# Two kinds of attention scores, alternating in the two halves of TensorE's rows

## The chip, the core and the metric

The kernel runs on one core of a Trainium2 chip: TensorE (PE, with its weight loads as PEld), VectorE (DVE), ScalarE (ACT), GpSimd (POOL) and SyncE (SP, which here issues nearly all DMAs), each with its own instruction stream, joined by semaphores. The metric is device microseconds (us) for one execution, the median of three runs. A second, profiled execution gives the trace, whose times are counted from the start of its span.

## What is computed

A network of two layers on x of 4 sequences of 512 tokens and 128 channels. Each half-layer adds its result to x:

```python
x = x + attention0(layernorm(x))   # 16 heads of 8 channels, causal, own k and v for each head
x = x + experts(layernorm(x))      # top 2 of 8 experts by a distance, gelu
x = x + attention1(layernorm(x))   # rotary, causal, one k and one v for all 16 heads
x = x + gated(layernorm(x))        # fp4-quantized gate, up and down products
```

The change is in the two attentions. For each head: att = softmax(q k^T / sqrt(8) with future keys masked), out = att v.

## The kernel before

**Tiling.** Attention is worked in 16 steps per layer: 4 sequences (b) times 4 groups (g) of 4 heads. Products in full precision are made from bf16 parts: q and k are each split into three bf16 terms, and six products of terms are stacked along the contraction, 6 x 8 = 48 rows (`SR`). The stacks are written to a scratch in HBM and read back per head into two tiles of 128 partitions, `stA` for the plain scores and `stB` for the turned ones. Rows past 48 hold zeros, and in `stB` three more rows hold the row maxima and ones, so that the maximum is subtracted inside the product.

**Two kinds of scores.** For a step, "S" computes plain scores (queries on partitions), 6 units (`S_UNITS`) by block of queries; each unit fills a pair of PSUM banks, two pairs in turn, and VectorE reduces it to row maxima (L828). "ST" computes the same scores turned (keys on partitions) one sequence later, 10 units (`NV`) of one bank, two banks in turn, and ScalarE raises them to powers (L715). A unit is its products (L589 for S, L613 for ST) and then one product of an identity with a mask that adds the causal mask to the diagonal blocks (L592, L616).

**The rest of a step.** "MP" on VectorE splits the maxima of a finished group into three bf16 terms (four instructions, L836 to L839); "MT" on TensorE turns them (L640), ScalarE copies them to `mrow`, and a DMA stores them for the ST of the next sequence. "PV" multiplies the powers with the values (L632, 16 f32 products, each in a strip of 32 of TensorE's columns, two records apiece), ScalarE copies the result, "OT" turns it back (L670) and VectorE divides (L847, L848). "XT", "Q", "K", "V" prepare the next sequence, "LN" and "NORM" the one after it; "ONT" and "WO" finish an earlier one. In layer 1, "QS", "QH", "KS", "KH" do the rotary part, and "V" also puts the keys together in `kA` with three VectorE instructions (L808 to L811).

**Order.** `attention_order` lists the steps of a layer by hand; each engine runs its own part of the one list in that order and waits on semaphores. Sequence number s runs from 0 to 5. With s = 0 there are only S units, with s = 1 to 3 both kinds (12 paired steps per layer), with s = 4 only ST units. "WARM" puts two 512-column products whose result nobody reads after each S unit (L621) where s = 0, in all of layer 0 and in two groups of layer 1. `network_order` merges the lists: the s = 0 of layer 1 with the last rounds of the experts, the s = 3 and 4 of layer 0 with routing, the s = 4 of layer 1 with the start of the fp4 part.

**What holds what back.** S unit n waits for the reduction of unit n - 2 (its bank pair), ST unit n for the power of unit n - 2, PV for all powers of its group, MT for MP, and the first S of a sequence in layer 1 for `kA`. TensorE takes its instructions in order, so any of these waits also holds all that is behind it.

## Time and profile before

| | us |
|---|---|
| median of three runs | 691.45 (690.47 to 691.49) |
| profiled execution | 692.83 |
| its span, first to last instruction | 691.1 |
| TensorE busy in the span | 578.2 |
| VectorE busy | 467.1 |
| ScalarE busy | 338.8 |
| mean granted TensorE clock | 0.965 |

Busy time is the union of an engine's instructions; the span is divided further by stretches below. The stretches used here: 30.3 to 65.0 us is layer 0 with S alone, 65.0 to 207.6 its twelve paired steps, 207.6 to 247.5 its ST alone; 383.3 to 436.9, 436.9 to 583.6 and 583.6 to 630.3 are the same three parts of layer 1. Between them lie the experts, and after them the fp4 part.

### The profile page before, as it was taken

To read this page: it belongs to the slowest core of one execution; us is meant where nothing else is said; L and a number is where in the kernel's file an instruction comes from. 1 tells how busy PE (TensorE), PEld (TensorE's weight loads), DVE (VectorE), ACT (ScalarE), POOL (GpSimd) and SP (SyncE) were. 2 spreads that over 40 slices of the span, in tenths; PEclk is the share of its full clock that TensorE was granted. 3 is DMA by queue.
4 is the path that set the end of the run, shared out by engine and by line. 5 is a ranking of instruction groups with operands and counts; after the bars stand their busy time and mean duration, and the time that the engine had idled before them with its cause. 6 is when DMAs were issued, how large, how long until landed. Compare 5 with 4: busy or idle time off the path is not lost.

```text
span 691.1 us, 12898 instructions
## 1 busy us (share of the span) xinstructions
PE 578.2 (84%) x4502; PEld 388.5 (56%) x4502; DVE 467.1 (68%) x1155; ACT 338.8 (49%) x654; POOL 222.5 (32%) x224
## 2 busy tenths in 40 slices
PE   3586999999888759979988799488998999897775
PEld 1344566565555337868966566254655666445544
DVE  4589787858893615765555566947876878565981
ACT  2021767667666625435535132346656666765221
POOL 6411010222234322362454025613022102234784
PEclk9999999999999988999999899979999999999987
DMA  8527787765412130122224014202103110000001
GB/s 258 138 48 185 170 231 142 157 157 104 89 38 59 40 104 25 54 76 68 75 74 113 10 32 120 66 25 88 32 25 96 37 38 27 14 14 1 15 17 30
DMA packets 51294, 53.43 MB, mean 77 GB/s; under 512 B 6975, under 2 KB 44081, under 8 KB 51201
## 3 DMA queue, kind: packets, MB, share of 16 engines
q1 hardware_dynamic: 49185, 48.42, 27.7%
q0 software_dynamic: 2048, 4.20, 2.2%
q8 instruction: 38, 0.62, 0.4%
q14 instruction: 23, 0.19, 0.1%
HBM read 33.56 MB, written 21.10 MB: 79 GB/s over the span
## 4 chain that ended last, share of the span: by engine, by line
PE 38%; DVE 15%; POOL 4%; issue 3%; ACT 3%; DMA 1%; SPq 1%; POOLq 0%; DVEq 0%; ACTq 0%
PE ps L632 5%; PE ps L1251 5%; DVE mx L828 4%; PE ps L613 4%; PE ps L589 4%; PE ps L1535 2%; PE ps L1239 2%; PE ps L658 2%; PE ps L592 1%; ACT pT L715 1%; PE ps L1230 1%; DVE xn L1145 1%; PE ps L616 1%; PE ps L1232 1%; PE ps L1233 1%
## 5 line engine op out<-in xcount | busy, mean ns | idle before, releaser
L828 DVE TENSOR_REDUCE mx<-ps 128x2 f32<-128x1024 f32 (+2 forms) x192 | 196.0, 1040 | 66.9 <-PE ps L592 66.0
L715 ACT ACTIVATE pT<-ps 128x512 f32<-128x512 f32 x320 | 182.9, 596 | 53.7 <-PE ps L616 50.2
L592 PE MATMUL ps<-mask_qk,identb 128*128 128x128 bf16 (+2 forms) x352 | 87.7, 249 | 0.0
L616 PE MATMUL ps<-mask_kq,identb 128*128 128x128 bf16 (+1 forms) x320 | 81.3, 254 | 0.0
L632 PE MATMUL ps<-pT,vA 128*32 128x512 f32 (+3 forms) x1024 | 77.0, 435 | 1.4 <-ACT pT L715 1.4
L613 PE MATMUL ps<-stB,kA 128*128 128x512 bf16 (+3 forms) x256 | 61.5, 306 | 11.3 <-ACT pT L715 10.7
L613 PE MATMUL ps<-stB 128*128 128x512 bf16 (+3 forms) x256 | 61.3, 305 | 5.7 <-ACT pT L715 4.4
L589 PE MATMUL ps<-kA,stA 128*128 128x512 bf16 (+3 forms) x256 | 57.6, 307 | 9.5 <-DVE mx L828 8.4
L589 PE MATMUL ps<-stA 128*128 128x512 bf16 (+3 forms) x256 | 58.6, 310 | 8.1 <-DVE mx L828 4.2
L632 PEld LDWEIGHTS ps<-pT,vA 128*32 128x32 f32 x1024 | 40.1, 110 | 31.3 <-issue 20.1
L1275 ACT ACTIVATE pT<-ps 128x512 f32<-128x512 f32 x46 | 27.4, 596 | 60.5 <-PE ps L1233 60.5
L1251 PE MATMUL ps<-w_sb,pT 128*128 x368 | 49.2, 277 | 0.8 <-ACT pT L1285 0.8
L1251 PEld LDWEIGHTS ps<-w_sb,pT 128*128 128x128 f32 x368 | 45.0, 193 | 1.9 <-issue 1.8
L756 ACT ACTIVATE oT<-ps 128x512 f32<-128x512 f32 x32 | 19.1, 597 | 48.6 <-PE ps L632 48.6
L613 PEld LDWEIGHTS ps<-stB,kA 128*128 128x128 bf16 x256 | 21.5, 99 | 37.3 <-ACT pT L715 25.1
L589 PEld LDWEIGHTS ps<-stA 128*128 128x128 bf16 x256 | 24.2, 100 | 28.3 <-issue 11.8
L589 PEld LDWEIGHTS ps<-kA,stA 128*128 128x128 bf16 x256 | 23.7, 100 | 26.9 <-DVE mx L828 10.2
L616 PEld LDWEIGHTS ps<-mask_kq,identb 128*128 128x128 bf16 x320 | 31.7, 99 | 11.1 <-issue 1.6
L613 PEld LDWEIGHTS ps<-stB 128*128 128x128 bf16 x256 | 22.2, 99 | 27.7 <-ACT pT L715 15.2
L592 PEld LDWEIGHTS ps<-mask_qk,identb 128*128 128x128 bf16 x352 | 35.3, 100 | 2.4 <-issue 0.6
L722 ACT ACTIVATE mrow<-ps 12x512 bf16<-12x512 f32 x32 | 18.6, 581 | 28.4 <-PE ps L640 28.2
L869 POOL TENSOR_TENSOR part<-q,part 128x512 bf16<-128x512 f32 x8 | 9.2, 1162 | 61.3 <-ACT part L746 61.3
(300 smaller groups left out, 1135.4 us busy)
## 6 DMA issues: line engine op xcount, KB each, us to landing
stA<-stack_scratch SPq DMA_DIRECT2D x48, 192.0 KB, 3.5
stB<-stack_scratch SPq DMA_DIRECT2D x48, 192.0 KB, 4.1
stack_scratch<-part SPq DMA_DIRECT2D x12, 384.0 KB, 3.2
stack_scratch<-part SPq DMA_DIRECT2D x12, 256.0 KB, 3.3
pairs_scratch<-b1r SPq DMA_DIRECT2D x46, 64.0 KB
pT<-pairs_scratch SPq DMA_DIRECT2D x46, 64.0 KB, 1.9
outs_scratch<-pT SPq DMA_DIRECT2D x46, 64.0 KB, 1.5
w_lo<-w_scratch SPq DMA_DIRECT2D x8, 256.0 KB, 4.0
```

Source lines behind the costliest of these rows:

```text
L589: pe.matmul(ps[:, bank, at:at + w], stA[:, 0, h, qb * P:w], kk[:, 0:w], start=(at == 0), stop=False)
L592: last = pe.matmul(diagonal, identb[:], mask_qk[:].unsqueeze(1).broadcast_to([P, per, P]), start=False, stop=True)
L613: last = pe.matmul(bank[:, at:at + w], kk[:, kb * P:(kb + 1) * P], stB[:, 0, h, kb * P:T], start=(at == 0), stop=False)
L616: last = pe.matmul(blocks, identb[:], mask_kq[:].unsqueeze(1).broadcast_to(blocks.shape), start=False, stop=True)
L632: last = pe.matmul(ps[VW * j:VW * (j + 1), O_BANK, kb * P:T], vA[:, kb, g * HG + j if layer == 0 else 0, :], pT[:, g % 2, j, off:off + w], ...
L658: pe.matmul(misc[0:m, :], w[:], xnT[:], start=True, stop=True).then_inc(a[name.lower()], 1)
L715: act.activation(dst_, src, ACT.Exp, scale=SCALE).then_inc(a["ex"], 1)
L722: act.activation(mrow[32 * (g % 2):32 * (g % 2) + 3 * HG, :], misc[0:3 * HG, :], ACT.Copy).then_inc(a["negm"], 1)
L756: act.activation(oT[:], ps[:, O_BANK, :], ACT.Copy).then_inc(a["oTs"], 1)
L828: nc.vector.tensor_reduce(mx[:, g % 2, qb, heads[0]:heads[0] + nh], src, AX.X, ALU.max).then_inc(a["maxd"], 1)
L1251: pe.matmul(o, hT[:, n % 2, c * P:(c + 1) * P], w2e[:, bass.ds(tiles[n] + c * D, D)], start=(c == 0), stop=False)
L1275: act.activation(h_sb[:, n % 2, :], ps[:, S_BANK[1] + n % 2, :], ACT.Gelu).then_inc(M["ge"], 1)
```

## The change

**Halves of rows.** The two stacks share one tile `st`: the S stack in partitions 0 to 63, the ST stack in 64 to 127. Each score product contracts over 64 rows instead of 128. The mask, which needs 128 rows of an identity, becomes two products: one with 64 rows of the identity over the whole diagonal block (128 columns), and one with a shifted identity `identx` over half of the block (64 columns). In layer 1 the keys are put together twice, in rows 0 to 47 and 64 to 111 (`MR` = 112), and so are the weights, tables and loads for them.

**Alternately.** A step "PAIR" issues one S unit and one or two ST units, product by product, by the columns that each kind has behind it (`side_by_side`, `BESIDE`). Semaphores and PSUM banks are as before.

**Order.** MP and MT come after PV, behind the first two units of the next group, instead of ahead of them; LN and NORM come earlier. "KEEP", two 512-column products that nobody reads, follows each OT.

**Smaller parts.** In layer 1 GpSimd builds `kA` for sequences 1 to 3 with five instructions; VectorE keeps the first. GpSimd's clearing of `stB` is gone, two copies for `identx` and four more load DMAs are new, and the fp4 part has its own scratch `tmp_h`.

TensorE, layer 1, a paired step: the first S unit and the ST unit after it. `stA`, `stB`, `st` are the stacks, `identb` and `identx` the identities. Before:

```order
L589 MATMUL ps<-kA,stA 128x512
L592 MATMUL ps<-mask_qk,identb 128x128
L589 MATMUL ps<-kA,stA 128x512
L592 MATMUL ps<-mask_qk,identb 128x128
L613 MATMUL ps<-stB,kA 128x512
L616 MATMUL ps<-mask_kq,identb 128x128
```

Now:

```order
L632 MATMUL ps<-kA,st 128x512
L666 MATMUL ps<-st,kA 128x512
L634 MATMUL ps<-mask_qk,identb 128x128
L668 MATMUL ps<-mask_kq,identb 128x128
L638 MATMUL ps<-mask_qk,identx 128x64
L672 MATMUL ps<-mask_kq,identx 128x64
L632 MATMUL ps<-kA,st 128x512
L634 MATMUL ps<-mask_qk,identb 128x128
L638 MATMUL ps<-mask_qk,identx 128x64
```

The ST unit moved in between the two products of the S unit, and each mask became two products.

**Shapes of TensorE's array.** Before, a product contracts over 128 rows with 128 columns (full), or writes a strip of 32 columns (PV, MT) or up to 64 (K, KS of layer 1); now there are also products over half of the rows (S, ST). Counted through TensorE's order from the first PV group to the next and so on, the shape changes 98 times in the whole program before and 327 times now: in the paired steps of both layers 56 and 161 times, ahead of the first PV (S alone of layer 0) 11 and 59, in S alone of layer 1 18 and 61, in ST alone of layer 0 six and 16 and of layer 1 seven and 30.

VectorE, layer 1, from the last maximum of one group (`mx<-ps 128x4`, L828, now L895) into the next. Before:

```order
L828 TENSOR_REDUCE mx<-ps 128x4
L836 TENSOR_TENSOR mpart<-fixed,mx 128x4x4
L837 SCALAR_TENSOR_TENSOR mrest<-mx,mpart 128x16
L838 TENSOR_TENSOR mpart<-mrest 128x4x4
L839 TENSOR_TENSOR mpart<-mrest,mpart 128x4x4
L828 TENSOR_REDUCE mx<-ps 128x2 x3
L804 TENSOR_TENSOR vraw<-ps,bvb 128x32
L808 TENSOR_SCALAR kA<-part,pick_sb 48x512
L809 SCALAR_TENSOR_TENSOR kA<-part,pick_sb,kA 48x512
L811 SCALAR_TENSOR_TENSOR kA<-part,pick_sb,kA 48x512
```

Now:

```order
L895 TENSOR_REDUCE mx<-ps 128x4
L895 TENSOR_REDUCE mx<-ps 128x2 x2
L903 TENSOR_TENSOR mpart<-fixed,mx 128x4x4
L904 SCALAR_TENSOR_TENSOR mrest<-mx,mpart 128x16
L905 TENSOR_TENSOR mpart<-mrest 128x4x4
L906 TENSOR_TENSOR mpart<-mrest,mpart 128x4x4
L895 TENSOR_REDUCE mx<-ps 128x2
L869 TENSOR_TENSOR vraw<-ps,bvb 128x32
```

MP stands behind two maxima of the next group, and the three instructions on `kA` are gone from here.

The diff, cut to its core:

```diff
-MR = SR
-KR = P
+HI = P // 2
+MR = HI + SR
...
+def plain_parts(u):
+    qb, heads = S_UNITS[u]
+    w = (qb + 1) * P
+    per = 512 // w
+    return [(c, m, (w,) * per + (per * P, per * HI)) for c in range(len(heads) // per) for m in range(per + 2)]
+def turned_products(u):
+    if u >= 2 * HG:
+        return [(2 * (u - 2 * HG) + m, 2, m * 256) for m in range(2)]
+    return [(u // 2, 1, 0), (u // 2, 3, 384)] if u % 2 else [(u // 2, 0, 0)]
+def turned_parts(u):
+    products = turned_products(u)
+    blocks = 1 if len(products) == 1 else 2
+    widths = tuple(T - kb * P for _, kb, _ in products) + (blocks * P, blocks * HI)
+    return [(m, widths) for m in range(len(widths))]
+BESIDE = [((0,), (0,)), ((1,), (1, 2)), ((2,), (3,)), ((3,), (4, 5)), ((4,), (6, 7)), ((5,), (8, 9))]
+def side_by_side(slot):
+    steps = []
+    ahead = 0
+    for u in BESIDE[slot][0]:
+        for c, m, widths in plain_parts(u):
+            steps.append((ahead, 0, ("S", u, c, m)))
+            ahead += widths[m]
+    ahead = 0
+    for u in BESIDE[slot][1]:
+        for m, widths in turned_parts(u):
+            steps.append((ahead, 1, ("ST", u, 0, m)))
+            ahead += widths[m]
+    return [step for _, _, step in sorted(steps)]
...
-                0: [[("MP", s - 1, 3)], [("MT", s - 1, 3), ("PV", s - 2, 3), ("VA", s - 1, 0)], early[0],
-                    [("OT", s - 2, 3)], *early[-2:]],
-                1: [[("MP", s, 0)], [("MT", s, 0), ("PV", s - 1, 0)], *late, [("OT", s - 1, 0), ("KM", s + 1, 0)]],
-                2: [[("MP", s, 1)], [("MT", s, 1), ("PV", s - 1, 1), ("SPLITQ", s + 1, 0), ("SPLITK", s + 1, 0)], [("WO", s - 2, 0)] * layer, [("LN", s + 2, 0)],
-                    [("OT", s - 1, 1)], []],
-                3: [[("MP", s, 2)], [("MT", s, 2), ("PV", s - 1, 2)], [("V", s + 1, 0)], [("NORM", s + 2, 0)],
-                    [("OT", s - 1, 2)], []],
+                0: [[], [("PV", s - 2, 3), ("VA", s - 1, 0), ("MP", s - 1, 3), ("MT", s - 1, 3)], early[0],
+                    [("OT", s - 2, 3), ("KEEP", s - 2, 3)], *early[-2:]],
+                1: [[], [("PV", s - 1, 0), ("MP", s, 0), ("MT", s, 0)], *late, [("OT", s - 1, 0), ("KEEP", s - 1, 0), ("KM", s + 1, 0)]],
+                2: [[], [("PV", s - 1, 1), ("SPLITQ", s + 1, 0), ("SPLITK", s + 1, 0), ("MP", s, 1), ("MT", s, 1), ("LN", s + 2, 0)],
+                    [("WO", s - 2, 0)] * layer, [], [("OT", s - 1, 1), ("KEEP", s - 1, 1)], []],
+                3: [[], [("PV", s - 1, 2), ("MP", s, 2), ("MT", s, 2), ("NORM", s + 2, 0)], [("V", s + 1, 0)], [],
+                    [("OT", s - 1, 2), ("KEEP", s - 1, 2)], []],
...
+            def scores(slot):
+                o = [("PAIR", s, g, slot)] * (s <= B)
+                o += [("S", s, g, u) for u in BESIDE[slot][0] if s < B]
+                o += [("ST", s - 1, g, u) for u in BESIDE[slot][1] if 1 <= s <= B]
+                return o + [("WARM", s, g, slot)] * warm(layer, s, g)
...
-            o += between(0) + scores(0) + turned_scores(0) + scores(1) + turned_scores(1) + between(1)
-            o += turned_scores(2) + scores(2) + between(2) + turned_scores(3, 4) + scores(3) + between(3)
-            o += turned_scores(5) + scores(4) + turned_scores(6) + between(4)
-            o += turned_scores(7) + scores(5) + turned_scores(8) + between(5) + turned_scores(9)
+            o += between(0) + scores(0) + scores(1) + between(1) + scores(2) + between(2)
+            o += scores(3) + between(3) + scores(4) + between(4) + scores(5) + between(5)
...
-        stA_all = sb("stA", [P, 2, 2 * HG, T], BF16)
-        stA = stA_all[0:KR]
-        stB = sb("stB", [KR, 2, 2 * HG, T], BF16)
+        st = sb("st", [P, 2, 2 * HG, T], BF16)
...
+            diagonal = ps[:, bank, 0:per * w].rearrange("p (h k) -> p h k", k=w)[:, :, w - P:w]
+            if m < per:
+                h = (g % 2) * HG + heads[c * per + m]
+                kk = st[0:HI, 1, h, :] if layer == 0 else kA[0:HI, b, :]
+                pe.matmul(ps[:, bank, m * w:(m + 1) * w], st[0:HI, 0, h, qb * P:w], kk[:, 0:w], start=(m == 0), stop=False)
+            elif m == per:
+                pe.matmul(diagonal, identb[0:HI, :], mask_qk[0:HI, :].unsqueeze(1).broadcast_to([HI, per, P]),
+                          start=False, stop=False)
+            else:
+                last = pe.matmul(diagonal[:, :, HI:P], identx[0:HI, :],
+                                 mask_qk[0:HI, 0:HI].unsqueeze(1).broadcast_to([HI, per, HI]), start=False, stop=True)
+                if (c + 1) * per == len(heads):
+                    last.then_inc(a["sc"], 1)
...
+            if m < len(products):
+                j, kb, at = products[m]
+                h = (g % 2) * HG + j
+                w = T - kb * P
+                kk = st[HI:P, 1, h, :] if layer == 0 else kA[HI:P, b, :]
+                pe.matmul(bank[:, at:at + w], kk[:, kb * P:(kb + 1) * P], st[HI:P, 0, h, kb * P:T], start=(m == 0), stop=False)
+            elif m == len(products):
+                pe.matmul(blocks, identb[HI:P, :], mask_kq[HI:P, :].unsqueeze(1).broadcast_to([HI] + list(blocks.shape[1:])),
+                          start=False, stop=False)
+            else:
+                part_ = blocks[:, :, 0:HI]
+                pe.matmul(part_, identx[HI:P, :], mask_kq[HI:P, HI:P].unsqueeze(1).broadcast_to([HI] + list(part_.shape[1:])),
+                          start=False, stop=True).then_inc(a["st"], 1)
...
+            if name == "PAIR":
+                for kind, unit, c, m in side_by_side(u):
+                    if kind == "S" and b < B:
+                        plain_scores(pe, layer, b, g, unit, c, m)
+                    elif kind == "ST" and b:
+                        turned_scores(pe, layer, b - 1, g, unit, m)
+            elif name in ("WARM", "KEEP"):
...
+            elif name == "V" and layer and b:
+                pool.wait_ge(a["kparts"], b + 1)
+                link(nc.gpsimd, nc.gpsimd.tensor_scalar(kA[0:MR, b, :], part[0:MR, 1, 0, :], pick_sb[:, 0:1], None, ALU.mult))
+                for k in (1, 2):
+                    link(nc.gpsimd, nc.gpsimd.tensor_scalar(kpart[:], part[0:MR, 1, k, :], pick_sb[:, k:k + 1], None, ALU.mult))
+                    ins = nc.gpsimd.tensor_tensor(kA[0:MR, b, :], kA[0:MR, b, :], kpart[:], ALU.add)
+                    if k == 1:
+                        link(nc.gpsimd, ins)
+                ins.then_inc(a["kacc"], 1)
...
+            for row, n in ((0, SR), (SR, HI - SR), (HI, SR)):
+                sp.dma_start(rk[row:row + n], rope_k[:, 0:n].rearrange("c p t -> p c t")).then_inc(ld_w1, 16)
+                sp.dma_start(pick_sb[row:row + n], pick[0:n]).then_inc(ld_w1, 16)
```

## Rows read from the trace of the kernel before

**Rows 1.** The page: busy time by engine; the chain that ended last, by engine.
```profile
PE 578.2 (84%) x4502; PEld 388.5 (56%) x4502; DVE 467.1 (68%) x1155; ACT 338.8 (49%) x654; POOL 222.5 (32%) x224
...
PE 38%; DVE 15%; POOL 4%; issue 3%; ACT 3%; DMA 1%; SPq 1%; POOLq 0%; DVEq 0%; ACTq 0%
```

**Rows 2.** Stretches: length, busy us by engine, granted clock, DMA share, GB/s.
```profile
30.30:65.00 34.70, 30.52 (x187) 16.12 (x186) 29.79 (x53) 5.30 (x9) 7.29 (x16) 1.00 0.41 103
65.00:207.60 142.60, 128.80 (x1168) 83.27 (x1166) 112.67 (x247) 93.92 (x169) 26.71 (x26) 0.98 0.61 136
207.60:247.50 39.90, 32.86 (x312) 17.29 (x312) 18.32 (x87) 25.72 (x48) 17.80 (x19) 1.00 0.19 49
...
383.30:436.90 53.60, 48.07 (x314) 33.15 (x315) 35.45 (x60) 15.04 (x33) 17.77 (x17) 0.94 0.22 59
436.90:583.60 146.70, 128.72 (x1140) 79.80 (x1139) 111.98 (x216) 87.45 (x155) 30.82 (x33) 0.97 0.16 47
583.60:630.30 46.70, 41.75 (x350) 23.35 (x348) 23.90 (x69) 30.07 (x61) 17.00 (x15) 1.00 0.05 15
```

**Rows 3.** Chain of waits, 500 to 535 us: start, us, what.
```profile
518.25 1.27 POOL q L875
519.54 0.63 ACT part L742
...
521.21 0.22 PE ps L589
521.48 0.22 PE ps L589
521.75 0.22 PE ps L613
522.02 0.22 PE ps L589
```

**Rows 4.** Groups by line and shape: busy us, mean ns, idle before.
```profile
L632 PE MATMUL ps<-pT,vA 128*32 128x512 f32 x256 | 35.5, 602 | 1.4 <-ACT pT L715 1.4
...
L632 PE MATMUL ps<-pT,vA 128*32 128x128 f32 x256 | 14.3, 273 | 0.0
...
L809 DVE SCALAR_TENSOR_TENSOR kA<-part,pick_sb,kA 48x512 bf16<-48x512 bf16 x4 | 3.0, 744 | 0.1
```

**Rows 5.** TensorE's timeline, 508.9 to 511.7 us: start, us, instruction.
```profile
508.95 0.27 PE L616 MATMUL ps<-mask_kq,identb 128*128 128x256 bf16 x1
509.15 0.33 PE L640 MATMUL ps<-identb,mpart 128*12 128x128 bf16 x3
509.27 0.63 PE L632 MATMUL ps<-pT,vA 128*32 128x512 f32 x3
...
509.38 2.32 PE L632 MATMUL ps<-pT,vA 128*32 128x512 f32 x29
511.62 0.39 PE L613 MATMUL ps<-stB,kA 128*128 128x512 bf16 x1
```

**Rows 6.** Timelines, 130 to 150 us and 144 to 145 us: weight loads.
```profile
130.06 0.32 PEld L589 LDWEIGHTS ps<-stA 128*128 128x128 bf16 x4
...
144.00 0.21 PEld L589 LDWEIGHTS ps<-stA 128*128 128x128 bf16 x3 [0.33 <-issue]
```

**Rows 7.** Waits, 65 to 207.6 us, then 437 to 583.6 us: us, times, longest.
```profile
DVE mx L828 <- PE ps L592: 19.1, 21, 1.7
...
PE ps L640 <- DVE mpart L839: 7.9, 6, 3.1
...
DVE mx L828 <- PE ps L592: 28.4, 25, 2.7
...
PEld ps L640 <- DVE mpart L839: 1.1, 4, 0.6
```

**Rows 8.** The page's groups of the reductions and the powers.
```profile
L828 DVE TENSOR_REDUCE mx<-ps 128x2 f32<-128x1024 f32 (+2 forms) x192 | 196.0, 1040 | 66.9 <-PE ps L592 66.0
L715 ACT ACTIVATE pT<-ps 128x512 f32<-128x512 f32 x320 | 182.9, 596 | 53.7 <-PE ps L616 50.2
```

**Rows 9.** SyncE's issues in the timeline, 0 to 36 us.
```profile
11.32 0.64 SPq L1685 DMA_DIRECT2D w_scratch<-in_L_ffn_W_dram  x1
...
17.69 0.41 SPq L528 DMA_DIRECT2D stack_scratch<-part  x1
```

More of the change, by code:

```diff
@@ L121, in attention_order @@
-                3: [[("MP", s, 2)], [("MT", s, 2), ("PV", s - 1, 2)], [("V", s + 1, 0)], [("NORM", s + 2, 0)],
-                    [("OT", s - 1, 2)], []],
-            }[g]
-            def scores(*units):
-                return [(n, s, g, u) for u in units for n in ("S",) + ("WARM",) * warm(layer, s, g) if s < B]
-            def turned_scores(*units):
-                return [("ST", s - 1, g, u) for u in units if 1 <= s <= B]
+                0: [[], [("PV", s - 2, 3), ("VA", s - 1, 0), ("MP", s - 1, 3), ("MT", s - 1, 3)], early[0],
+                    [("OT", s - 2, 3), ("KEEP", s - 2, 3)], *early[-2:]],
@@ L537, in attention_sync @@
             elif name in ("LOADA", "LOADB"):
[L538 removed]
+                row, ld, used, per = (0, "loadA", "sc", NS) if name == "LOADA" else (HI, "loadB", "st", NV)
                 ws = slice((g % 2) * HG, (g % 2 + 1) * HG)
                 if name == "LOADA" and i == 0 and layer == 0:
[L541 removed]
+                    sp.wait_ge(cleared, 2)
                 if name == "LOADA" and g == 0:
@@ L563, in score_pair, with plain_scores @@
             return S_BANK[0 if layer and n <= ALONE else n % 2]
-        def attention_tensor(pe, take, layer, name, b, g, u):
+        def plain_scores(pe, layer, b, g, u, c, m):
             a = A[layer]
-            i = b * G + g
-            if name == "S":
-                qb, heads = S_UNITS[u]
-                n = i * NS + u
+            qb, heads = S_UNITS[u]
+            n = (b * G + g) * NS + u
+            w = (qb + 1) * P
+            per = 512 // w
+            bank = score_pair(layer, n) + c
+            if c == 0 and m == 0:
                 if u == 0:
-                    pe.wait_ge(cleared, 3)
+                    pe.wait_ge(cleared, 2)
+                    pe.wait_ge(made, 8)
                     pe.wait_ge(loads["loadA"][g], loaded(layer, b))
@@ L582, in attention_tensor, with turned_scores @@
                     pe.wait_ge(a["maxd"], n - 1)
[L583 to L596 removed]
+            diagonal = ps[:, bank, 0:per * w].rearrange("p (h k) -> p h k", k=w)[:, :, w - P:w]
[11 more added lines that the diff above has]
+                    last.then_inc(a["sc"], 1)
+        def turned_scores(pe, layer, b, g, u, m):
+            a = A[layer]
+            i = b * G + g
+            n = i * NV + u
+            products = turned_products(u)
+            bank = ps[:, ST_BANK[n % 2], :]
+            if m == 0:
                 if u == 0:
@@ L605, in attention_tensor @@
                     pe.wait_ge(a["ex"], n - 1)
-                bank = ps[:, ST_BANK[n % 2], :]
-                todo = ([(u // 2, 0, 0)], [(u // 2, 1, 0), (u // 2, 3, 384)])[u % 2] if u < 2 * HG else [
-                    (2 * (u - 2 * HG) + m, 2, m * 256) for m in range(2)]
-                for j, kb, at in todo:
-                    h = (g % 2) * HG + j
-                    w = T - kb * P
-                    kk = stB[:, 1, h, :] if layer == 0 else kA[:, b, :]
-                    last = pe.matmul(bank[:, at:at + w], kk[:, kb * P:(kb + 1) * P], stB[:, 0, h, kb * P:T],
-                                     start=(at == 0), stop=False)
-                blocks = diagonal_blocks(bank, u)
-                last = pe.matmul(blocks, identb[:], mask_kq[:].unsqueeze(1).broadcast_to(blocks.shape),
-                                 start=False, stop=True)
-                last.then_inc(a["st"], 1)
-            elif name == "WARM":
+            blocks = diagonal_blocks(bank, u)
+            if m < len(products):
[11 more added lines that the diff above has]
+                          start=False, stop=True).then_inc(a["st"], 1)
+        def attention_tensor(pe, take, layer, name, b, g, u):
+            a = A[layer]
+            i = b * G + g
+            if name == "PAIR":
[5 more added lines that the diff above has]
+            elif name in ("WARM", "KEEP"):
                 for _ in range(2):
@@ L743, in attention_scalar @@
             elif name in ("QM", "KM"):
-                c, m = "QK".index(name[0]), (P, SR)[layer and name == "KM"]
+                c, m = "QK".index(name[0]), (P, MR)[layer and name == "KM"]
                 act.wait_ge(a[name[0].lower() + "rest"], b + 1)
@@ L939, in setup_tensor @@
                 take(setup["su_took"], 1)
-                for k, (row, n) in enumerate(((0, P), (2, P), (3, P), (5, SR), (6, SR))):
+                for k, (row, n) in enumerate(((0, P), (2, P), (3, P), (5, MR), (6, MR))):
                     last = pe.matmul(misc[0:n, k:k + 1], rows[0:1, row, 0:n], ones[0:1, 0:1], start=True, stop=True)
@@ L1762, in _ @@
             nc.gpsimd.memset(fill[:], 1.0).then_inc(made, 1)
-            pool.wait_ge(made, 6)
+            for at in (0, HI):
+                nc.gpsimd.tensor_copy(identx[:, at:at + HI], ident[:, HI - at:P - at]).then_inc(made, 1)
+            pool.wait_ge(made, 8)
             for stage, *step in order:
```

105 lines of the change are left out of this document (44 added, 61 removed).

## Prediction, made before the changed kernel was run

> **What bounds the kernel now.** The page first: TensorE is busy in 84% of the span and holds the largest share of the chain that ended last, VectorE the next [rows 1]. Averages hide that the attentions are a minority of stages with one limit, so I cut the span into stretches [rows 2]. In the twelve paired steps of layer 0, TensorE is busy 128.80 of 142.60 us, VectorE 112.67 and ScalarE 93.92; layer 1 reads alike. Over all 24 paired steps that is 12.05 us a step, with TensorE busy 10.73, VectorE 9.36, ScalarE 7.56. TensorE is the bound, VectorE is near behind. The chain of a paired step shows it instruction by instruction: score products follow one another without a gap, every 0.27 us for 512 columns and their 128 of mask, and the chain leaves TensorE mainly for the rotary part, whose GpSimd and ScalarE pieces the change leaves as they are [rows 3]. So 0.27 / 640 = 0.42 ns a column for a bf16 product on the full array, at a granted clock of 0.97 to 1.00.
>
> **Scores, paired steps.** A step's S units take 7168 columns: 2 x 1280, 2 x 1024, 1536 and 1024, masks included; the ST units as many. One after another: 14336 x 0.422 = 6.05 us. Now each mask has half as many columns again, 8192 a kind. If the two halves of the rows work at once, a slot lasts as long as its longer kind; the six slots of BESIDE come to 1408, 1600, 1152, 1600, 1792 and 1792 columns, 9344 in all, or 3.94 us. That saves 2.11 us a step, 50.6 us in 24.
>
> Do halves work at once? Nothing before contracts over half of the rows. The nearest rows are PV's strips of columns: per f32 column a strip product takes (602 - 273) / 384 = 0.857 ns [rows 4], and a step's 10240 columns would take 8.8 us one after another, where the timeline has them done from 509.27 to the next product at 511.62, 2.35 us [rows 5]. So four strips run nearly four at once, weight loads included. I take full overlap of two halves from this row; the other end, no overlap, is 16384 columns or 6.91 us, 0.86 us more than before.
>
> A step's score products rise from 53 to 74, each with a weight load. Three loads in 0.21 us with 0.10 for one lie 0.055 us apart; four in 0.32 us lie 0.073 apart [rows 6]. At 0.055 the 74 take 4.07 us, hardly over 3.94; at 0.073 they take 5.4 us, which is a rival below.
>
> **KEEP.** 1024 columns, 0.43 us, 32 times: 10.3 us in the paired steps, 3.5 in the ST-alone ones. They sit in TensorE's order, so they cost where it is the bound.
>
> **Changes of shape.** The mask of 508.95 has 256 columns, 0.11 us, so it has streamed by 509.06, and the strips of MT begin at 509.15: 0.09 us. PV's last record begins at 511.70 - 0.27 = 511.43, needs 0.11, and the full product begins at 511.62: 0.08 [rows 4, 5]. I take 0.09 for each change to or from half rows too, from these nearest rows; the other end is 0. In the paired steps 105 changes are added, 9.5 us. The Trainium skill says as much for every mode (TensorEngine Tiling, Key Properties: changing the tiling mode, not just the tile, drains the engine); by it all 229 added changes pay, 20.6 us, and if only strips drained, none would.
>
> TensorE's sum in the paired steps: -50.6 + 10.3 + 9.5 = -30.8 us, 1.28 a step, from 10.73 to 9.45 busy.
>
> **VectorE's order and GpSimd's keys.** MT waits for MP 7.9 us in layer 0 and 1.1 in layer 1 [rows 7]. With PV ahead of MT, its 2.3 us [rows 5] cover two maxima (1.04 us each on average [rows 8]) only in part and then MP, so some wait remains: I take -4 (0 to -9). The three builds of kA taken from VectorE are 3 x 3 x 0.74 = 6.7 us [rows 4], 0.28 a step; GpSimd's five instructions of some 1.2 us each (the nearest row is 1.27 [rows 3]) lie behind its last part of the keys, a step and a half before the first S needs them, and GpSimd is busy 30.8 of 146.7 us [rows 2]: hidden. Uncovered they would cost 3 x 6 us.
>
> **What is late next.** VectorE needs 9.36 - 0.28 = 9.08 us a step against 9.45 of TensorE, two engines in turn over two bank pairs, so less of their waits can hide. If all of VectorE's waits for scores (19.1 + 28.4 us, 1.98 a step [rows 7]) stayed, a step would be 11.06 us, 0.29 short of the gain; if all its idle time stayed, 2.69 a step, 11.77. I take +8 us in all (0 to +24), by the first. ScalarE's ten powers of 0.596 [rows 8] leave it further from the bound.
>
> **Steps with one kind alone.** Eight S and eight ST steps gain nothing from halves and pay 1024 more columns, 0.43 us, each. In layer 0, S alone: 1.7 for columns and 48 changes 4.3, around WARM above all; but VectorE is busy 86% there [rows 2] and hides half: +3. S alone in layer 1, among the experts, TensorE busy 90%: 1.7 + 3.9 = 5.6, I take +4.5. ST alone with KEEP: 1.7 + 1.7 + 0.9 = 4.3 in layer 0 (TensorE 82%), +2.5; 1.7 + 1.7 + 2.1 = 5.5 in layer 1 (89%), +4. Together +14 (0 to +21).
>
> **Start.** The four more loads, at up to 0.64 us an issue, end SyncE's list near 14.5 us instead of 11.96, before the first store, which is issued at 17.69 [rows 9]: nothing. Uncovered, they would cost 2.6 us. The granted clock I leave as it is: it was near 1.00 in stretches with TensorE busy from 82 to 90% [rows 2], and after the change it is busy some 87%.
>
> **Sum.** -30.8 - 4 + 8 + 14 = -12.8 us on the profiled execution's 692.83, so 680.0; it lies 1.38 over the median of the runs, so 678.6 for the median.
>
> **Rivals.**
> *Better: halves cost no change of shape, and VectorE keeps up.* -50.6 + 10.3 - 9 = -49.3 in the paired steps; alone 16 x 0.43 + 3.5 = 10.4, half hidden, +5: -44, or 647 us. For it: VectorE still has 16% to spare. Against: both edges of the strips show the pause. Chance 0.16.
> *Slower: VectorE becomes the bound.* Its idle time of 2.69 a step stays, so a paired step takes 11.77 us and gains only 0.28: -7, and the alone steps cost +14: +7, 698.5. It decides where a paired step gains less than 14 / 24 = 0.6 us. For it: the two engines need 9.1 and 9.45 us and wait for each other in every unit. Against: MP and LN now run while TensorE does PV. Chance 0.14.
> *Slower: the halves overlap only in part.* If a weight load of one half waits for the other, the 74 loads at 0.073 us bound a step, 5.4 us: -15.6 + 10.3 + 9.5 - 4 + 8 + 14 = +22, 713.6. Against: PV's loads of four strips are hidden. Chance 0.08. The Trainium skill has four row tiles at 3.07 times one (TensorE: Matmul & The Clock Gate, Measured speedup vs the span model); as an estimate from it, two halves would take 6.91 / 1.54 = 4.5 us, 13 us more than my sum, 692; the strips, at nearly four, speak for less loss.
> *It doesn't do what it says: halves take turns.* 24 x (0.86 + 0.43 + 0.39) = +40, and +14: 745. Chance 0.08.
>
> **How the numbers follow.** The forecast has 0.54, its own range 668 to 691. What a measurement of this kernel can tell from no change is about 0.2%. The forecast's case gives 0.50 to faster, 0.02 each to the same and to slower; the better rival 0.16 to faster; VectorE's 0.03, 0.03, 0.08; partial overlap 0.01 to the same and 0.07 to slower; no overlap 0.08 to slower. So 0.69, 0.06, 0.25. The range runs from 648 to 706: it leaves out the two overlap cases at the top and a part of the better one, about 0.2.
>
> **What would show it.** Right: in the paired steps, an S and an ST product begin within some hundredths of a microsecond of each other; TensorE's busy time a step falls to some 9.5 us and a step to about 10.9; VectorE is busy near 85%; the alone stretches grow by 2 to 5 us each; gaps of 0.09 us stand at the edges of the slots. Wrong: starts of the two kinds 0.2 us apart (no overlap), a VectorE without waits (its bound), waits on kA with GpSimd as the releaser, or a granted clock below 0.95 in the paired stretches.

## The result and the profile after

The changed kernel takes 762.14 us (median of ten runs, 758.52 to 771.33) where the kernel before, run beside it, takes 691.47: a ratio of 1.1005, 95% interval 1.0966 to 1.1044. The forecast was 678.6. One of these ten runs (771.33) and one of e4's four below are in the chip's slower state and are left out of the ratios. Its profiled execution took 762.96 us, with a span of 761.2 and a mean granted clock of 0.91 (0.965 before).

The page, as [rows 1]: busy time by engine, and the chain that ended last by engine.

```profile
PE 621.1 (82%) x5238; PEld 387.8 (51%) x5238; DVE 462.5 (61%) x1146; ACT 339.0 (45%) x654; POOL 236.6 (31%) x240
...
PE 56%; DVE 21%; ACT 9%; issue 7%; POOL 4%; DMA 1%; SPq 1%; POOLq 0%; DVEq 0%; ACTq 0%
```

VectorE and ScalarE do what they did before; TensorE, whose load was to fall, is busy 43 us longer. The stretches, as [rows 2] (length, busy us of PE, PEld, DVE, ACT, POOL, granted clock, DMA share, GB/s): layer 0 S alone, paired, ST alone, then the same of layer 1.

```profile
31.90:78.40 46.50, 41.93 (x231) 18.76 (x232) 30.08 (x52) 5.29 (x9) 6.21 (x15) 0.93 0.27 70
78.40:235.50 157.10, 125.98 (x1444) 72.85 (x1440) 112.49 (x248) 92.78 (x169) 26.66 (x26) 0.92 0.54 127
235.50:287.90 52.40, 46.66 (x326) 23.79 (x326) 18.34 (x87) 26.22 (x47) 18.39 (x19) 0.74 0.13 35
423.20:495.60 72.40, 64.36 (x361) 38.28 (x361) 34.15 (x53) 16.10 (x32) 30.93 (x29) 0.76 0.19 53
495.60:649.10 153.50, 122.70 (x1406) 69.01 (x1406) 108.67 (x216) 86.26 (x156) 38.52 (x35) 0.93 0.15 40
649.10:698.00 48.90, 44.34 (x363) 24.77 (x363) 23.32 (x66) 29.98 (x59) 17.02 (x15) 1.00 0.05 14
```

With both traces cut at the same events (first maximum, first and last power of a part), the stretches before are 34.7, 142.6, 37.1, 54.9, 146.4 and 43.2 us. So the paired stretches grew by 14.5 and 7.1 us, and the alone stretches, where halves can gain nothing, by 11.8, 15.3, 17.5 and 5.6: 50 of 72 us. The two longest growths go with clocks of 0.74 and 0.76, where before it was 1.00 and 0.94.

**The halves do work at once.** TensorE's and VectorE's timeline in a paired step of layer 0: start, us, instruction, and in brackets the wait before it.

```profile
131.50 0.33 PE L632 MATMUL ps<-st 64*128 64x384 bf16 x1
131.50 0.39 PE L666 MATMUL ps<-st 64*128 64x512 bf16 x1
...
132.20 0.96 DVE L895 TENSOR_REDUCE mx<-ps 128x2 f32<-128x768 f32 x1 [0.88 <-PE ps L638]
...
133.33 0.28 PE L632 MATMUL ps<-st 64*128 64x256 bf16 x1
133.34 0.39 PE L666 MATMUL ps<-st 64*128 64x512 bf16 x1
```

An S and an ST product begin within 0.01 us of each other, the first sign that the prediction named. The Trainium skill has products with short contractions run at once when each has rows of its own (TensorE: Matmul & The Clock Gate, Why this matters for your kernels); this trace agrees. The pause at a change of shape is there too. A half product of 128 columns, 0.05 us at 0.42 ns a column, and the full product behind it:

```profile
103.25 0.22 PE L672 MATMUL ps<-mask_kq,identx 64*128 64x128 bf16 x1
103.40 0.66 PE L736 MATMUL ps<-ident,oT 128*128 128x128 f32 x4
```

That leaves 0.10 us between them, where 0.09 was taken.

**What that is worth at full clock.** Steps two to five of layer 0 run at a clock of 1.00 in both traces (the columns are those of the stretches). Before, then now:

```profile
78.02:120.84 42.82, 41.51 (x390) 26.42 (x389) 32.90 (x63) 30.14 (x55) 4.19 (x5) 1.00 0.82 189
```

```profile
94.05:137.22 43.17, 37.92 (x482) 21.87 (x480) 32.27 (x63) 29.74 (x55) 4.19 (x5) 1.00 0.76 192
```

TensorE's busy time fell from 10.38 to 9.48 us a step, with KEEP in it, and the step did not get shorter: 10.71 and 10.79 us. TensorE's idle time rose from 1.3 to 5.3 us in the four steps. The waits in them (us in all, times, longest), now:

```profile
DVE mx L895 <- PE ps L638: 8.6, 12, 1.2
...
PEld ps L698 <- issue: 3.9, 16, 0.3
PE ps L666 <- ACT pT L781: 3.8, 8, 0.8
```

Before, ST products waited 0.4 us there for powers, and VectorE 7.6 for scores. Units that arrive sooner find their banks still held, and VectorE, busy 8.07 us a step as before (8.23), waits as long as ever. KEEP and the new list have a part in this too; e3 and e8 below tell the parts from each other.

**A wait that grew.** MT on TensorE waits for MP on VectorE. Over the whole run, before and now:

```profile
PE ps L640 <- DVE mpart L839: 8.3, 7, 3.1
```

```profile
PE ps L706 <- DVE mpart L906: 23.6, 16, 5.5
```

The longest one now, in the timeline of VectorE and TensorE at the first paired step of layer 0:

```profile
78.58 0.48 DVE L1094 MEMSET b1r<- 128x512 f32 x1 [0.17 <-DVE row L1092]
...
80.00 0.68 DVE L1097 TENSOR_TENSOR b1r<-on_all,b1r 8x512 fp32r<-8x512 f32 x1
...
81.78 2.36 DVE L895 TENSOR_REDUCE mx<-ps 128x2 f32<-128x1024 f32 x2
84.17 0.18 DVE L903 TENSOR_TENSOR mpart<-fixed,mx 128x16 bf16<-128x16 f32 x1
...
85.03 0.59 PE L706 MATMUL ps<-identb,mpart 128*12 128x128 bf16 x4 [5.49 <-DVE mpart L906]
```

MP's operands, the maxima of the group before, were ready at 78.2, but VectorE first does setup work that stands there too and then two maxima of the next group; MT and all behind it stand until 85.03.

**TensorE is busy at half clock.** The granted clock knows two levels here, 0.50 (1.2 GHz) and 1.00 (2.4 GHz). A stretch in ST alone of layer 0 now, and one in S alone of layer 1 before (its last 1.8 us are paired):

```profile
241.50:258.50 17.00, 16.87 (x89) 8.43 (x88) 7.30 (x38) 6.56 (x11) 6.13 (x6) 0.50 0.14 37
```

```profile
415.00:440.00 25.00, 22.01 (x163) 13.69 (x161) 19.38 (x34) 7.97 (x16) 15.32 (x17) 1.00 0.47 116
```

Now TensorE is busy 16.87 of 17.00 us, about half of it with products over 64 rows and the rest with PV, full products and products of one to eight columns, and stays at 1.2 GHz throughout; before, busy 22.01 of 25.00 us with products over 128 rows, it runs at 2.4. The Trainium skill lets activity release the throttle and has the clock follow how busy the engine has been (TensorE: Matmul & The Clock Gate, What's actually happening); by busy time alone these two rows are the wrong way round, and the measurement decides.

The longest stay at half clock lies in S alone of layer 1 and begins at one of MT's waits for MP:

```profile
466.82 0.59 PE L706 MATMUL ps<-identb,mpart 128*12 128x128 bf16 x4 [1.49 <-DVE mpart L906]
```

```profile
466.85:504.40 37.55, 32.60 (x164) 14.68 (x164) 19.10 (x31) 7.14 (x12) 22.53 (x22) 0.50 0.19 51
```

In the kernel before, no stay at half clock in an attention stretch is longer than 6.8 us.

### The profile page after: what moved, and what is told of

Read it like the earlier page. It is cut to its first block, busy times and chain, and to the rows that moved or that the text cites. A ratio compares the mean times of both kernels' runs of the same rounds, so it can differ in the third digit from the quotient of the medians.

```text
span 761.2 us, 14398 instructions
## 1 busy us (share of the span) xinstructions
PE 621.1 (82%) x5238; PEld 387.8 (51%) x5238; DVE 462.5 (61%) x1146; ACT 339.0 (45%) x654; POOL 236.6 (31%) x240
## 3 DMA queue, kind: packets, MB, share of 16 engines
q1 hardware_dynamic: 49441, 48.69, 24.5%
## 4 chain that ended last, share of the span: by engine, by line
PE 56%; DVE 21%; ACT 9%; issue 7%; POOL 4%; DMA 1%; SPq 1%; POOLq 0%; DVEq 0%; ACTq 0%
PE ps L698 8%; DVE mx L895 7%; PE ps L632 6%; PE ps L666 6%; ACT pT L781 5%; PE ps L1326 4%; PE ps L687 4%; PE ps L724 3%; PE ps L736 2%; PE ps L1314 2%; PE ps L1610 2%; PE ps L668 2%; PE ps L634 2%; ACT mrow L788 1%; DVE xn L1220 1%
## 5 line engine op out<-in xcount | busy, mean ns | idle before, releaser
L895 DVE TENSOR_REDUCE mx<-ps 128x2 f32<-128x1024 f32 (+2 forms) x192 | 197.8, 1042 | 110.6 <-PE ps L638 109.9
L634 PE MATMUL ps<-mask_qk,identb 64*128 64x128 bf16 (+2 forms) x352 | 92.2, 262 | 0.0
L668 PE MATMUL ps<-mask_kq,identb 64*128 64x128 bf16 (+1 forms) x320 | 84.8, 265 | 0.0
L666 PE MATMUL ps<-st,kA 64*128 64x512 bf16 (+3 forms) x256 | 63.7, 316 | 19.4 <-ACT pT L781 18.6
L666 PE MATMUL ps<-st 64*128 64x512 bf16 (+3 forms) x256 | 66.2, 326 | 13.9 <-ACT pT L781 13.0
L638 PE MATMUL ps<-mask_qk,identx 64*128 64x64 bf16 (+2 forms) x352 | 75.9, 216 | 0.0
L632 PE MATMUL ps<-kA,st 64*128 64x512 bf16 (+3 forms) x256 | 68.2, 333 | 7.1 <-DVE mx L895 6.3
L632 PE MATMUL ps<-st 64*128 64x512 bf16 (+3 forms) x256 | 65.3, 320 | 10.3 <-DVE mx L895 5.3
L672 PE MATMUL ps<-mask_kq,identx 64*128 64x64 bf16 (+1 forms) x320 | 69.3, 216 | 0.0
L1326 PE MATMUL ps<-w_sb,pT 128*128 x368 | 50.6, 282 | 0.6 <-ACT pT L1360 0.6
L687 PE MATMUL ps<-identb 128*128 128x512 bf16 x136 | 49.7, 454 | 0.0
L638 PEld LDWEIGHTS ps<-mask_qk,identx 64*128 64x128 bf16 x352 | 36.2, 103 | 17.9 <-issue 7.7
L672 PEld LDWEIGHTS ps<-mask_kq,identx 64*128 64x128 bf16 x320 | 32.3, 101 | 11.0 <-issue 3.0
```

Source lines behind the costliest of these rows:

```text
L632: pe.matmul(ps[:, bank, m * w:(m + 1) * w], st[0:HI, 0, h, qb * P:w], kk[:, 0:w], start=(m == 0), stop=False)
L634: pe.matmul(diagonal, identb[0:HI, :], mask_qk[0:HI, :].unsqueeze(1).broadcast_to([HI, per, P]), start=False, stop=False)
L638: last = pe.matmul(diagonal[:, :, HI:P], identx[0:HI, :], mask_qk[0:HI, 0:HI].unsqueeze(1).broadcast_to([HI, per, HI]), start=False, stop= ...
L666: pe.matmul(bank[:, at:at + w], kk[:, kb * P:(kb + 1) * P], st[HI:P, 0, h, kb * P:T], start=(m == 0), stop=False)
L668: pe.matmul(blocks, identb[HI:P, :], mask_kq[HI:P, :].unsqueeze(1).broadcast_to([HI] + list(blocks.shape[1:])), start=False, stop=False)
L672: pe.matmul(part_, identx[HI:P, :], mask_kq[HI:P, HI:P].unsqueeze(1).broadcast_to([HI] + list(part_.shape[1:])), start=False, stop=True).t ...
```

## The experiments

All in one table: median us, ratio to the kernel before with its 95% interval, granted clock, us at half clock within the six attention stretches, us that MT waits for MP. Each ratio of e1 to e16 is against the kernel before as run beside it (692.2 to 692.5 us); the last three columns are of the profiled execution.

| run | us | ratio | clock | half clock | MT waits |
|---|---|---|---|---|---|
| before | 691.5 | | 0.965 | 23 | 8.3 |
| changed | 762.1 | 1.1005 (1.0966–1.1044) | 0.910 | 115 | 23.6 |
| e1 | 736.3 | 1.0629 (1.0600–1.0657) | 0.955 | 41 | 24.5 |
| e2 | 729.9 | 1.0571 (1.0513–1.0629) | 0.945 | 58 | 25.4 |
| e3 | 760.4 | 1.0999 (1.0947–1.1051) | 0.904 | 126 | 22.6 |
| e4 | 762.5 | 1.1012 (1.0977–1.1047) | 0.912 | 103 | 4.8 |
| e5 | 717.4 | 1.0348 (1.0315–1.0380) | 0.949 | 48 | 25.4 |
| e6 | 709.6 | 1.0239 (1.0206–1.0271) | 0.954 | 33 | 3.6 |
| e7 | 695.1 | 1.0040 (1.0005–1.0074) | 0.961 | 34 | 8.4 |
| e8 | 704.9 | 1.0154 (1.0110–1.0198) | 0.927 | 69 | 5.0 |
| e9 | 720.9 | 1.0427 (1.0390–1.0464) | 0.952 | 40 | 26.4 |
| e10 | 688.4 | 0.9942 (0.9918–0.9967) | 0.962 | 24 | 8.4 |
| e11 | 691.4 | 0.9982 (0.9960–1.0004) | 0.960 | 27 | 8.4 |
| e12 | 723.0 | 1.0474 (1.0434–1.0515) | 0.930 | 81 | 5.0 |
| e13 | 709.3 | 1.0261 (1.0216–1.0306) | 0.977 | 14 | 5.4 |
| e14 | 698.4 | 1.0089 (1.0054–1.0125) | 0.967 | 27 | 3.1 |
| e15 | 689.9 | 0.9957 (0.9933–0.9981) | 0.960 | 25 | 8.9 |
| e16 | 693.8 | 1.0024 (1.0001–1.0048) | 0.956 | 37 | 5.3 |

**e1, all products over 128 rows again.** The changed kernel with two tiles, each with its zeros, and one mask a unit; order, KEEP and keys as changed.

```diff
-                kk = st[0:HI, 1, h, :] if layer == 0 else kA[0:HI, b, :]
-                pe.matmul(ps[:, bank, m * w:(m + 1) * w], st[0:HI, 0, h, qb * P:w], kk[:, 0:w], start=(m == 0), stop=False)
+                r = P if full else HI
+                kk = stA[0:r, 1, h, :] if layer == 0 else kA[0:r, b, :]
+                pe.matmul(ps[:, bank, m * w:(m + 1) * w], stA[0:r, 0, h, qb * P:w], kk[:, 0:w], start=(m == 0), stop=False)
```

> The changed kernel in its own order (pairs, MP and MT behind PV, KEEP, keys by GpSimd), but every score product contracts over all 128 rows again, with two stack tiles and one mask product per block. Theory C (products over half of the rows let the granted clock fall, and the low clock makes most of the 70 us): the clock returns to 0.95 or more, S alone of layer 1 to about 54 us from 72, the whole to 695 to 710 us. Theory W (the new order and the waits that it makes are the cost, the clock falls because TensorE waits): the time stays above 740 us and the clock near 0.91.

736.3 us, between the two expectations: without any overlap of halves the kernel is 26 us faster, and 45 us over the kernel before remain. Half rows are one cause, not the only one.

**e2, halves in the paired steps alone.** As e1, with half rows where both kinds run; the edit is shown against e1.

```diff
-    return True
+    return s in (0, B)
```

> Halves only where both kinds are issued in pairs; steps with S alone or ST alone contract over all 128 rows. Theory C: the alone stretches come back to the times of before (34.7, 39.9, 53.6 and 46.7 us, with about 0.4 a step for KEEP) at a clock near 1.00, and the whole to 695 to 715 us. Theory W: the alone stretches stay long, above 740 us in all.

729.9 us, 6 us under e1. S alone of layer 1 takes 59.8 us (72.4 changed), ST alone of layer 0 41.7 (52.4). The half rows lose most where they stand alone; where they overlap the medians differ by 6 us in their favour, though the intervals touch.

**e3, without KEEP.**

```diff
-            elif name in ("WARM", "KEEP"):
+            elif name == "WARM":
```

> The changed kernel without the two unread products after each OT. Theory C: these are products over all rows, so without them the clock falls further (below 0.91) and the time stays at 762 us or rises. If KEEP is only a cost on TensorE's path: 13.8 us less, 748 us, the clock as it was.

760.4 us: the intervals of e3 and of the changed kernel nearly coincide, so KEEP costs some 2 us in all. But it isn't without effect. The four full-clock steps of layer 0, without it:

```profile
90.20:131.68 41.48, 37.05 (x474) 21.41 (x472) 32.19 (x63) 29.55 (x54) 4.19 (x5) 1.00 0.79 198
```

That is 10.37 us a step against 10.79 with KEEP: it costs 0.42 there, as forecast. Elsewhere it seems to give that back in clock: the four runs of e3 have 0.885 to 0.904, those of the changed kernel 0.903 to 0.920. In ST alone of layer 1, the profiled kernels of this set without KEEP (e3, e6, e8, e12) spend 3 to 14 us at half clock, those with it (changed, e1, e2, e16) none.

**e4, half rows in the kernel before, without overlap.** Order and everything else as before; S and ST products and two masks, all over rows 0 to 63.

```diff
-                    kk = stA[:, 1, h, :] if layer == 0 else kA[:, b, :]
+                    kk = stA[0:64, 1, h, :] if layer == 0 else kA[0:64, b, :]
```

> The kernel before in its own order, but all score products, S and ST, contract over rows 0 to 63 only, so they cannot overlap; masks as two products. Theory C: the granted clock falls in the alone stretches to 0.8 or less although TensorE is not less busy, and the time is above 750 us. If the clock does not mind half rows: 24 x 0.86 + 16 x 0.43 + some 150 shape changes x 0.09 = 41 us more, 732 us, the clock near 0.96.

762.5 us, as slow as the changed kernel. A window of its first paired step, with TensorE busy all the time, at half clock:

```profile
80.00:90.00 10.00, 10.00 (x48) 5.32 (x51) 5.17 (x9) 3.87 (x7) 0.00 (x0) 0.50 0.42 81
```

**e13, the control for e4.** The same extra mask columns, but all over 128 rows.

```diff
+                        last = pe.matmul(diagonal[:, :, 64:P], identb[:],
+                                         zed[:, 0:64].unsqueeze(1).broadcast_to([P, per, 64]), start=False, stop=True)
```

> Control for e4: the kernel before, all score products over 128 rows, and behind each mask a second product of zeros of as many columns as e4's second mask has (1024 a kind and step more, 65 500 in all, 27.5 us at 0.42 ns if TensorE bounds every step). Theory H (products over half of the rows let the clock fall, columns don't): 705 to 720 us, a mean clock of 0.95 or more, paired stretches with at most 15 us at half clock. Rival (more columns of bf16 products, more instructions or more changes are the cause): 745 us or more with a mean clock near 0.91, as e4.

709.3 us. The clock of its four runs is 0.961 to 0.977, no lower than that of the kernel before beside it (0.955 to 0.969). So the columns cost 17 us, and contracting over 64 rows in place of 128, at equal columns, equal order and no overlap, costs 53 more. Half of the added half-clock time, (103 - 14) / 2 = 45 us, would account for most of it (an estimate); the rest is left to changes of shape. Half rows, with the changes of shape that they bring, are the cause of the lower clock; the two were not tried apart.

They don't forbid the full clock. Further on in the same paired stretch, e4 runs at it with the same products:

```profile
93.72:175.64 81.92, 80.54 (x789) 53.23 (x782) 53.87 (x103) 51.81 (x93) 12.55 (x13) 1.00 0.67 154
```

What differs is how long a low clock lasts: up to 23.9 us in e4 and 37.5 in the changed kernel. In the runs whose scores all go over 128 rows (e1, e5 to e7, e9 to e11, e13 to e15) no stay in an attention stretch is longer than 6.8 us.

**e5, the new list alone, in the kernel before.** MP, MT, LN and NORM as changed, no KEEP. **e9, a part of it:** MP and MT alone. **e10, the rest:** LN and NORM alone. A line of e9's edit, without its end, then one of e10's:

```diff
-                1: [[("MP", s, 0)], [("MT", s, 0), ("PV", s - 1, 0)], *late,
+                1: [[], [("PV", s - 1, 0), ("MP", s, 0), ("MT", s, 0)], *late,
...
-                3: [[("MP", s, 2)], [("MT", s, 2), ("PV", s - 1, 2)], [("V", s + 1, 0)], [("NORM", s + 2, 0)],
+                3: [[("MP", s, 2)], [("MT", s, 2), ("PV", s - 1, 2), ("NORM", s + 2, 0)], [("V", s + 1, 0)], [],
```

> The kernel before with one edit: the list of the rest of a step as in the change (MP and MT behind PV, LN and NORM earlier), without KEEP; scores unit by unit over 128 rows as before. Theory M (the place of MP and MT makes the 44 us that e1_full_rows keeps: ScalarE copies oT first and mrow late, and the next product that needs the same bank waits): about 715 to 735 us, the paired stretches 10 us longer each. Theory P (pairs are the cost: two ST units in a row outrun ScalarE, then both kinds wait): 685 to 695 us.

> The kernel before with a half of the moved list alone: MP and MT behind PV (so MP behind two maxima of the next group on VectorE), LN and NORM where they were. Theory M (the maxima ahead of MP are what the moved list costs, since TensorE stands at MT and everything behind MT stands with it): nearly all of the 26 us of the moved list come back, 710 to 718 us, the waits of MT for MP are there as in e5 (near 5 us at the first paired step). Rival N (LN's and NORM's VectorE pieces, now ahead of the maxima of the third and fourth unit, hold the scores' banks): at most 8 us here, 691 to 699.

> The kernel before with the other half of the moved list: LN and NORM two slots earlier, MP and MT where they were. Theory M: 690 to 696 us. Rival N: 708 to 716 us, with waits of score products for a maximum that stands behind LN or NORM.

717.4, 720.9 and 688.4 us: the list costs 25 us by itself (692.5 beside it), MP and MT are all of it and some more, and LN and NORM earlier give 0.6%. The row of e9 that answers to the wait above:

```profile
PE ps L640 <- DVE mpart L839: 26.4, 13, 5.5
```

**e14, MT behind PV, MP left where it was** (and LN and NORM as in e10).

```diff
-                1: [[("MP", s, 0)], [("MT", s, 0), ("PV", s - 1, 0)], *late,
+                1: [[("MP", s, 0)], [("PV", s - 1, 0), ("MT", s, 0)], *late,
```

> The kernel before with LN and NORM earlier (as in e10, 688.4 us) and MT behind PV on TensorE, while MP stays where it was on VectorE, ahead of the maxima. Theory V (MP's place on VectorE made TensorE stand): TensorE's wait for MP falls from 8.4 us to 2 or less, 682 to 688 us. Rival T (MT's later place on TensorE is the cost, since the powers and PV behind it come later): 695 us or more without long waits of MT for MP.

698.4 us: the wait fell to 3.1 us, yet the kernel is 10 us slower than e10. Neither theory stands alone: MT's later place costs 10 us without waiting for MP, and MP's place behind the maxima some 19 more (e5 less e14, which differ besides only in the order of SyncE's stores). What the later MT costs can be seen in ScalarE's and TensorE's timelines behind a PV of layer 0, in e10, then in e14:

```profile
89.34 2.32 PE L632 MATMUL ps<-pT,vA 128*32 128x512 f32 x29
89.55 0.59 ACT L722 ACTIVATE mrow<-ps 12x512 bf16<-12x512 f32 x1
...
91.75 0.60 ACT L756 ACTIVATE oT<-ps 128x512 f32<-128x512 f32 x1 [1.61 <-PE ps L632]
...
92.24 1.73 ACT L715 ACTIVATE pT<-ps 128x512 f32<-128x512 f32 x3
```

```profile
89.30 2.36 PE L632 MATMUL ps<-pT,vA 128*32 128x512 f32 x32
...
91.72 0.60 ACT L756 ACTIVATE oT<-ps 128x512 f32<-128x512 f32 x1 [1.72 <-PE ps L632]
...
92.34 0.59 ACT L722 ACTIVATE mrow<-ps 12x512 bf16<-12x512 f32 x1
...
92.95 1.73 ACT L715 ACTIVATE pT<-ps 128x512 f32<-128x512 f32 x3
...
93.61 0.39 PE L613 MATMUL ps<-stB 128*128 128x512 bf16 x1 [0.61 <-ACT pT L715]
```

With MT ahead of PV, ScalarE copies `mrow` while TensorE does PV. With MT behind, that copy of 0.59 us stands between the copy of PV's result and the next powers, and TensorE waits for one of them. The four full-clock steps take 11.03 us each, against 10.52 in e10 (44.13 and 42.09 us in all); 24 such steps would be 12 us, an estimate near the 10 measured.

**e6, pairs over 128 rows with the old list.** As e1, without KEEP, old places of MP, MT, LN, NORM. **e8:** the same with halves in the paired steps (as e2).

> The changed kernel's pairs over all 128 rows, with the list of the rest of a step as before (MP and MT ahead of PV) and no KEEP; keys by GpSimd. Theory P: the paired stretches stay near 157 us each and the whole at 720 to 735 us. Theory M: the paired stretches come back to 143 to 147 us and the whole to 690 to 705 us.

> Halves where both kinds are paired, all 128 rows where one kind is alone (as e2_halves_paired), with the list of the rest of a step as before and no KEEP. Theory M: with the waits on MT gone the overlap shows, 670 to 690 us. Theory P: 715 to 730 us, no better than e2_halves_paired by more than the place of MP is worth.

709.6 and 704.9 us. Issuing the two kinds alternately costs little in itself (e6's paired stretches: 143.6 and 148.0 us), and letting them overlap wins 5 us, while half clock in the paired stretches rises from 15 to 52 us. The four full-clock steps, e6, then e8:

```profile
79.81:122.70 42.89, 41.28 (x386) 26.42 (x389) 32.87 (x63) 30.31 (x54) 4.23 (x5) 1.00 0.81 192
```

```profile
78.45:119.06 40.61, 36.44 (x474) 22.89 (x472) 32.95 (x63) 29.32 (x54) 4.18 (x5) 1.00 0.84 202
```

10.72 and 10.15 us a step: at full clock, and with all else equal, the overlap is worth 0.57. In 24 steps that would be 14 us (an estimate), more than the 5 that are left after what the lower clock takes.

**e12, the changed kernel with the old list,** without KEEP.

> The changed kernel with the old list (MP, MT, LN and NORM where they were, no KEEP); halves of the rows everywhere, keys on GpSimd. If the list's price adds to that of the halves (26 us, as between e1 and e6): 733 to 739 us. If the list only gave the clock an occasion to fall that half rows give it anyway: 745 to 762 us, with the alone stretches at the lower clock as in the changed kernel.

723.0 us: here the list, with KEEP, is worth 39 us, more than its 25 in the kernel before; the long stay at half clock in S alone of layer 1 is gone (10 us there, 35 in the changed kernel). Its four full-clock steps, as above:

```profile
83.61:124.17 40.56, 36.35 (x474) 22.91 (x472) 32.95 (x63) 29.32 (x55) 4.19 (x5) 1.00 0.84 200
```

10.14 us a step against 10.71 before: halves at full clock do gain. Of the 0.65 by which the changed kernel's step is longer, KEEP is 0.42 (e3) and the list the rest.

**e7, keys on GpSimd, in the kernel before.** **e11:** those of sequences 2 and 3 alone.

```diff
+                if b:
+                    return
                 dve.wait_ge(a["kparts"], b + 1)
```

> The kernel before with one edit: keys of sequences 1 to 3 of layer 1 put together by GpSimd. If this is hidden and VectorE is next in line: 686 to 690 us. If GpSimd's five instructions come late or slow VectorE: 693 to 700 us.

> The kernel before with the keys of sequences 2 and 3 alone on GpSimd; those of sequence 1, which there stood behind the indirect transfers of the experts, stay with VectorE. Theory Q (the keys on GpSimd cost only where its queue is full of transfers, and gain where VectorE is near the bound): the S-alone stretch of layer 1 is back at 54 to 56 us, the paired stretch of layer 1 keeps its gain of 3 us, 687 to 690 us. Rival: the gain of 3 us in the paired stretch was chance of the clock, 691 to 693 us.

695.1 and 691.4 us. Timeline of GpSimd and TensorE in e7 for sequence 1:

```profile
431.81 0.95 POOL L1505 DMA_INDIRECT w_sb<-outs_scratch,pos_i  x1 [0.30 <-issue]
...
432.81 1.58 POOL L873 TENSOR_SCALAR kA<-part,pick_sb 48x512 bf16<-48x512 bf16 x1
434.49 1.56 POOL L875 TENSOR_SCALAR rows<-part,pick_sb 48x512 bf16<-48x512 bf16 x1
...
439.01 1.14 POOL L876 TENSOR_TENSOR kA<-kA,rows 48x512 bf16<-48x512 bf16 x1
...
440.40 0.59 PE L592 MATMUL ps<-kA,stA 128*128 128x512 bf16 x1 [6.27 <-POOL kA L876]
```

The keys stand behind the experts' indirect DMAs on GpSimd's queue, though their parts were ready at 418.7, and take 7.3 us there; VectorE had them at 433.7 before. TensorE waits 6.27 us. Left out for sequence 1, the stretch is back at 54.8 us (60.7 in e7, 54.9 before), and no gain beyond the uncertainty is left.

**e15, e10 and e11 together. e16, the same with halves in the paired steps and KEEP.**

> The kernel before with the two parts that cost nothing: LN and NORM earlier (e10: 688.4 us) and the keys of sequences 2 and 3 on GpSimd (e11: 691.4 us, before 692.2). If they add: 687 to 688.5 us. If LN's move already gave VectorE what the keys would: 688 to 690 us.

> Halves of the rows in the paired steps alone (as e8, 704.9 us), the old places of MP and MT, LN and NORM earlier, keys of sequences 2 and 3 alone on GpSimd, and KEEP (512 full-row columns twice a group). If full-row products in between lift the clock: half-clock time in the paired stretches falls from 17 and 35 us to below 10 and 15, 680 to 692 us, at or below before. If not: 695 to 703 us with the paired stretches at 0.90 to 0.93.

689.9 and 693.8 us. LN's move and the late keys do not add. Freed of its other parts, the idea costs 0.2% against before and 3.9 us against e15; half clock in its paired stretches is 31 us (e8 52), between the two expectations, so it improved, but whether KEEP or the other two edits did that was not tried apart. The best kernel of all is e10, the kernel before with LN and NORM earlier.

## Why the prediction was wrong

**The account.** Taking the change back part by part: the list and KEEP 39.1 us (changed to e12), half rows in the alone steps 18.1 (e12 to e8), the keys of sequence 1 taken back, with LN's move and KEEP in again, 11.1 (e8 to e16), the paired steps themselves 3.9 (e16 to e15). That is 72 us, of which e15 lies 2 under the kernel before. As an estimate from the table, half of the added half-clock time is (115 - 23) / 2 = 46 us, and MT's added wait 15: 61 of the 71. It is an upper bound, as half clock costs nothing while TensorE waits, and the two meet where a wait begins a stay at half clock.

**"The granted clock I leave as it is" failed.** The reason given, that it was near 1.00 in stretches with TensorE busy 82 to 90%, held for products over 128 rows. With products over 64 rows the clock, once down, can stay at 0.50 with TensorE busy all the time (e4 against e13: 53 us). The alone steps, predicted at +14 us from columns and changes of shape, cost 50.

**"MT wait -4 (0 to -9)" failed by its sign.** PV covers two maxima only in part, as the step said; but in S alone and in the first paired step there is no PV to cover them, and in the latter setup work stands ahead of them on VectorE. The wait rose by 15.3 us: 8.4 in S alone, 2.4 in that first step, 4.4 in the paired steps of layer 1. The step looked at paired steps and left out those places, and it left out ScalarE's copy of `mrow` (e14). The move alone costs 29 us (e9). The 1.1 us read for layer 1 are a row of weight loads; TensorE's own wait there was 0.4.

**The score term, -50.6 us, was right in mechanism and too large in size.** The starts lie within 0.01 us, as named. But at full clock, without KEEP and with the old list, TensorE's busy time falls by 1.29 us a step (e12: 10.38 to 9.09), where -50.6 and +9.5 give 1.71, and the step by 0.57 (e8). That the changed kernel's 9.48 us busy and 10.79 us a step meet the forecast's 9.45 and 10.9 is luck: the same four steps had 10.38 and 10.71 before. The 12.05 that the step was measured from is a mean that holds longer first steps and waits.

**"What is late next", +8 us, was too small.** Of the 1.29 us, 0.72 a step goes into waits for powers and maxima, some 17 us in 24 steps (an estimate), inside its bounds of 0 to 24. In the changed kernel's four steps all of VectorE's idle time stays, as the named rival has it (2.7 us a step, 2.5 before), though VectorE is busy 75% there and 72% in the whole paired stretch of layer 0, not 85.

**Keys hidden: failed for one of three sequences,** with the releaser that the text named as a sign, at the "uncovered" price of 6 us. **KEEP, +10.3 us,** was right at full clock, 0.42 us a step for 0.43, but the whole costs about 2, within the uncertainty: the term left out what full-row products seem to do for the clock (e3). **Start, 0:** it costs 1.6 us.

**The range, 648 to 706,** missed since no rival held a lower clock, and the worst one, 745, was of another mechanism, which the starts exclude.
